# First products of two experts ahead of the turn of x1's second half, with two gates exchanged between VectorE and GpSimd

**Trace summary.** How to read it: one execution, slowest core, us unless ns; L and a number is a source line. 1 busy time by engine, 2 the same in 40 slices (tenths; PEclk the granted TensorE clock), 3 DMA queues, 4 the chain that set the end, 5 groups by cost and what they waited for, 6 DMA issues and landing times.

```text
span 53.7 us, 937 instructions; the slowest of 8 cores (52.9 to 53.7 us)
## 1 busy us (share of the span) xinstructions
PE 48.9 (91%) x304; PEld 38.6 (72%) x304; DVE 37.4 (70%) x88; ACT 35.4 (66%) x62; POOL 27.8 (52%) x46
## 2 busy tenths in 40 slices
PE   4999999999999999999599999999999999998600
PEld 4995272324369999988499888788889989996500
DVE  0000469999759799968678899594999599947700
ACT  4500187999969999967678956619782857952600
POOL 6988970099000059799900009999966665400000
PEclk9999999999999999999999999999999999999999
DMA  0699589995000000000000000000000000000051
GB/s 0 124 307 259 137 270 297 291 313 191 10 0 0 0 12 0 0 0 6 0 6 0 0 0 0 0 0 0 6 0 0 12 0 0 0 0 0 0 145 51
DMA packets 1989, 3.27 MB, mean 61 GB/s; under 512 B 192, under 2 KB 1216, under 8 KB 1984
## 3 DMA queue, kind: packets, MB, share of 16 engines
q1 hardware_dynamic: 1984, 3.22, 21.1%
HBM read 2.95 MB, written 0.26 MB: 60 GB/s over the span
## 4 chain that ended last, share of the span: by engine, by line
PE 76%; DVE 10%; ACT 6%; issue 2%; ACTq 0%; DVEq 0%
PE psD L250 7%; PE psD L292 4%; PE psD L243 3%; PE psD L245 3%; PE psD L244 3%; PE psA L258 3%; DVE conv L751 3%; PE psZ L243 3%; PE psZ L245 3%; PE psC L375 3%; PE psZ L244 3%; DVE conv L736 3%; PE psD L297 2%; PE psA L346 2%; PE psD L308 2%; PE psD L375 2%
## 5 line engine op out<-in xcount | busy, mean ns | idle before, releaser
L250 PE MATMUL psD<-const-float32-0.0 128*128 128x128 f32 x24 | 5.0, 377 | 0.8 <-PEq L1200 0.8
L250 PEld LDWEIGHTS psD<-const-float32-0.0 128*128 128x128 f32 x24 | 4.5, 284 | 0.7 <-issue 0.7
L970 DVE CAST pick_r<-pick 128x1024 fp32r<-128x1024 f32 x1 | 0.8, 755 | 6.1 <-POOL pick L1060 6.1
L553 ACT ACTIVATE conv<-psA,lead 128x512 f32<-128x512 f32 x2 | 1.5, 770 | 4.4 <-PE psA L258 4.4
L1117 POOL TENSOR_TENSOR w_l<-w_raw,w_h 128x768 fp32r<-128x768 f32 x2 | 3.6, 1806 | 0.0
L1081 POOL TENSOR_TENSOR decayed_z_c<-ae,sz_c 128x256 f32<-128x256 f32 x1 | 0.7, 727 | 5.5 <-ACT ae L586 5.5
L660 ACT ACTIVATE s_act<-psC,lead 128x512 f32<-128x512 f32 x4 | 2.8, 689 | 1.1 <-PE psC L245 1.0
L736 DVE SCALAR_TENSOR_TENSOR conv<-psA,lead,conv 128x511 f32<-128x511 f32 (+1 forms) x4 | 3.0, 748 | 0.6 <-ACT conv L553 0.5
L292 PE MATMUL psD<-xconv,wdt_sb 128*128 128x512 f32 x6 | 3.4, 644 | 0.0
L1128 POOL TENSOR_TENSOR h_l<-term,h_h 128x512 fp32r<-128x512 f32 x2 | 2.6, 1303 | 1.4 <-ACT h_h L667 1.4
L1123 POOL TENSOR_TENSOR b_hl<-b_raw,b_hl 9x128 fp32r<-9x128 f32 x1 | 0.4, 448 | 5.4 <-DVE comb L929 5.4
(11 more groups left out here) (251 smaller groups left out, 173.0 us busy)
## 6 DMA issues: line engine op xcount, KB each, us to landing
w_raw<-w_dram SPq DMA_DIRECT2D x3, 384.0 KB, 9.3
w_turned<-w_dram SPq DMA_DIRECT2D x1, 576.0 KB, 8.8
lead<-lead_dram SPq DMA_DIRECT2D x1, 352.0 KB, 3.5
lead<-lead_dram SPq DMA_DIRECT2D x1, 288.5 KB, 4.3
out_dram<-o_tm SPq DMA_DIRECT2D x2, 128.0 KB, 2.1
wdt_sb<-w_dt_dram SPq DMA_DIRECT2D x1, 224.0 KB, 5.4
wout_gate<-w_out_gate_dram SPq DMA_DIRECT2D x1, 132.0 KB, 6.5
wz_sb<-w_z_dram SPq DMA_DIRECT2D x1, 96.0 KB, 4.1
```

Source lines behind the costliest of these rows:

```text
L250: pe.matmul(dst[:, 0:P], nothing, nothing, start=True, stop=True)
```

**Old kernel.**

| | before |
|---|---|
| median of 3 runs (range) | 55.42 us (55.22 to 55.64) |
| the profiled execution | 55.5 us, span 53.7 us |
| spans of the 8 cores | 52.9 to 53.7 us |
| granted TensorE clock, mean per core | 0.979 to 1.0 |
| busy share of the span | PE 91%, DVE 70%, ACT 66%, POOL 52% |
| PE in the chain that ended last | 76% |
| TensorE's wait for something a semaphore names, 26 to 48 us | 0.6 us, once: the turn of the second half, for VectorE's norm |
| an expert product over 256 columns in the chain | 0.12 us |
| ScalarE's table load behind its x1 copy | 1.28 us, from 27.82 us |

**Reference program.**

```python
xz = x @ W_in.T;  x_inner, z = split(xz, 2)
x_conv = silu(depthwise_conv3(x_inner) + conv_b)
dt = softplus(x_conv @ dt_w.T + dt_b);  A_exp = exp(A * dt)
y = cumsum(x_conv * dt * A_exp, axis=1) * A_exp + x_conv * Dp
x1 = layernorm(x + (y * silu(z)) @ W_out.T)

scores = softmax(x1 @ gate_w.T);  combine = top-2 scores, zero elsewhere
y = sum over experts k of combine[:, k] * ((silu(x1 @ W1 + B1) * (x1 @ W3 + B3)) @ W2 + B2)
z = (silu(x1 @ sw1 + sb1) * (x1 @ sw3 + sb3)) @ sw2 + sb2
out = layernorm(x1 + y + z)
```

**Change tried.** On VectorE the gate of C follows C's scan, which now writes in place in PSUM, and the gate of A's last half moves to GpSimd; both halves of A's sums now lie in SBUF. On TensorE one filling matmul is gone, and the turn of the second half comes behind the high products of experts 0 and 1 over the first half. On ScalarE the high part of the first half comes ahead of the reciprocal deviation of the second, and the copy of x1 is gone; GpSimd adds x1h and x1l instead. VectorE compares the scores ahead of the low part of the second half. The weights' turn has another bank (that of expert 1's g product), and experts 4 to 8 swap their two pairs of banks.

```diff
--- before.py
+++ after.py
@@ -105,7 +105,7 @@
         skip_a, skip_c = sb("skip_a", [P, T]), sb("skip_c", [P, HALF])
         decayed_z_a, decayed_z_c = sb("decayed_z_a", [P, T]), sb("decayed_z_c", [P, HALF])
         y_a, y_c = sb("y_a", [P, T]), sb("y_c", [P, HALF])
-        sums_a, sums_c = sb("sums_a", [P, HALF]), sb("sums_c", [P, HALF])
+        sums_a = sb("sums_a", [P, 2, HALF])
 
 
         eps = sb("eps", [P, 1])
@@ -145,17 +145,17 @@
         ps_scores = tuple(bank[:].rearrange("p (c n) -> p c n", c=2)[:, :, P:DS] for bank in (psA, psZ))
         ps_turn = psC[:, 0:HALF], psDC[:, 0:HALF]
         ps_fold_gate, ps_fold = psC[:, 0:NE], psC[:, NE:NE + 2 * DS].rearrange("p (t n) -> p t n", t=2)
-        ps_weights = psDF
+        ps_weights = psA[:, 0:T]
         ps_sum = (psZC[:, 0:HALF], psA[:, T:T + HALF])
         ps_c = (psZA, psA[:, 0:T])
 
-        bank_of = [0, 1, 2, 3] + [2 - k % 2 * 2 for k in range(4, NX)]
+        bank_of = [0, 1, 2, 3] + [k % 2 * 2 for k in range(4, NX)]
         g_banks, u_banks = (psDF, psA[:, 0:T], psC[:], psZC), (psDO, psA[:, T:2 * T], psDC, psZA)
         ps_g, ps_u = [g_banks[b] for b in bank_of], [u_banks[b] for b in bank_of]
         ps_var = psZA[:, 0:2], psA[:, 0:2]
         ps_fin = [ps[:, 0:P] for ps in (ps_g[7], ps_u[7], ps_g[8], ps_u[8])]
 
-        used_before = [0] * 4 + [3, 1] + [k - 1 for k in range(6, NX)]
+        used_before = [0] * 4 + [1, 3] + [k - 1 for k in range(6, NX)]
 
         lead_loaded = [sem("lead_loaded0"), sem("lead_loaded1")]
         wz_loaded, wdt_loaded, wout_loaded = (sem(n + "_loaded") for n in ("wz", "wdt", "wout"))
@@ -406,7 +406,7 @@
             def turn_weights():
                 pe.wait_ge(ident_built, 1)
                 pe.wait_ge(weights_ready, 1)
-                pe.wait_ge(g_silu_done, 1)
+                pe.wait_ge(g_silu_done, 2)
                 for c in range(NCH):
                     last = pe.transpose(ps_weights[:, c * P:(c + 1) * P], comb[:, c, :], ident[:])
                 last.then_inc(weights_turned, 1)
@@ -439,12 +439,8 @@
             def expert_1(k):
 
                 pe.wait_ge(w13_low, k // GROUP + 1)
-                if k == 2:
-                    pe.wait_ge(x1_copied, 1)
                 if k == 3:
                     pe.wait_ge(scores_scaled, 2)
-                if k == 5:
-                    pe.wait_ge(weights_copied, 1)
                 if k > 3:
                     pe.wait_ge(g_silu_done, used_before[k])
                 mm3(ps_g[k], w13_h[:, k, 0], w13_l[:, k, 0], x1h[:], x1l[:]).then_inc(g_ready, 1)
@@ -497,7 +493,6 @@
             combine_totals()
             center_layer_2(1)
             center_layer_2(2)
-            keep_warm_adding_zero(1)
             project_y_a(0)
             project_y_c()
             project_y_a(1)
@@ -505,10 +500,11 @@
             keep_warm(psDF, 3)
             turn_x1(0)
             keep_warm(psDF, 1)
-            turn_x1(1)
             for i in range(2):
                 early_expert_high(0, i)
                 early_expert_high(1, i)
+                if i == 0:
+                    turn_x1(1)
                 early_expert_low(0, i)
                 early_expert_low(1, i)
             expert_1(2)
@@ -605,12 +601,6 @@
                 act.wait_ge(x1_turned, i + 1)
                 act.activation(x1h[:, at], ps_turn[i], ACT.Copy).then_inc(x1_high, 1)
 
-            def copy_x1(i):
-
-                at = slice(i * HALF, (i + 1) * HALF)
-                act.wait_ge(x1_low, i + 1)
-                act.activation(x1T[:, at], ps_turn[i], ACT.Copy).then_inc(x1_copied, 1)
-
             def square_x1():
 
                 act.wait_ge(out_projected, 2)
@@ -694,11 +684,10 @@
             square_x1()
             x1_inv_std(0)
             norm_x1(1)
+            high_x1(0)
             x1_inv_std(1)
-            high_x1(0)
             norm_x1(3)
             high_x1(1)
-            copy_x1(0)
             act.preload_act_table_set("silu_and_others")
             silu_scores()
             expert_silu(0)
@@ -801,21 +790,19 @@
                 dve.wait_ge(term_ready[AF], 1)
                 if i == 1:
                     dve.wait_ge(summed_a, 1)
-                terms = psDO[:, HALVES[i]]
-                cumulate(terms if i else sums_a[:], terms, sums_a[:, HALF - 1:HALF] if i else total[:, 0:1], summed_a)
+                cumulate(sums_a[:, i], psDO[:, HALVES[i]], sums_a[:, 0, HALF - 1:HALF] if i else total[:, 0:1], summed_a)
 
             def cumulate_c():
 
                 dve.wait_ge(term_ready[C], 2)
                 dve.wait_ge(carry_ready, 1)
-                cumulate(sums_c[:], psDC[:, HALVES[1]], ps_carry, summed_c)
-
-            def gate_a_last():
-
-                dve.wait_ge(summed_a, 2)
-                dve.wait_ge(decayed_z_ready, 2)
-                dve.tensor_tensor(y_a[:, HALVES[1]], psDO[:, HALVES[1]], decayed_z_a[:, HALVES[1]],
-                                  ALU.mult).then_inc(y_ready_a[1], 1)
+                cumulate(psDC[:, HALVES[1]], psDC[:, HALVES[1]], ps_carry, summed_c)
+
+            def gate_c():
+
+                dve.wait_ge(summed_c, 1)
+                dve.wait_ge(decayed_z_ready, 1)
+                dve.tensor_tensor(y_c[:], psDC[:, HALVES[1]], decayed_z_c[:], ALU.mult).then_inc(y_ready_c, 1)
 
             def gate_skip_a():
                 dve.wait_ge(silu_done, AO + 1)
@@ -948,6 +935,7 @@
 
             def add_x1():
                 dve.wait_ge(layer_2_done, 2 * NX - 2)
+                dve.wait_ge(x1_copied, 1)
                 dve.tensor_tensor(fin[:, HALVES[0]], ps_sum[0], x1T[:, HALVES[0]], ALU.add).then_inc(fin_ready, 1)
 
             def square_sum():
@@ -986,8 +974,8 @@
             weigh_decay_own()
             cumulate_a(0)
             cumulate_c()
+            gate_c()
             cumulate_a(1)
-            gate_a_last()
             x1_stats(0)
             x1_var(0)
             x1_stats(2)
@@ -998,8 +986,8 @@
             norm_x1(2)
             scale_scores(1)
             low_x1(0)
+            compare_scores()
             low_x1(1)
-            compare_scores()
             choose_two()
             exp_from_silu()
             weigh_choice()
@@ -1085,14 +1073,16 @@
                 pool.wait_ge(z_silu_done, 1)
                 pool.tensor_tensor(decayed_z_a[:], ae[:, AO], sz_a[:], ALU.mult).then_inc(decayed_z_ready, 1)
 
-            def gate_a_first():
-                pool.wait_ge(summed_a, 1)
+            def gate_a(i):
+                pool.wait_ge(summed_a, i + 1)
                 pool.wait_ge(decayed_z_ready, 2)
-                pool.tensor_tensor(y_a[:, HALVES[0]], sums_a[:], decayed_z_a[:, HALVES[0]], ALU.mult).then_inc(y_ready_a[0], 1)
-
-            def gate_c():
-                pool.wait_ge(summed_c, 1)
-                pool.tensor_tensor(y_c[:], sums_c[:], decayed_z_c[:], ALU.mult).then_inc(y_ready_c, 1)
+                pool.tensor_tensor(y_a[:, HALVES[i]], sums_a[:, i], decayed_z_a[:, HALVES[i]], ALU.mult).then_inc(y_ready_a[i], 1)
+
+            def sum_x1():
+
+                pool.wait_ge(x1_low, 1)
+                pool.tensor_tensor(x1T[:, HALVES[0]], x1h[:, HALVES[0]].bitcast(F32), x1l[:, HALVES[0]].bitcast(F32),
+                                   ALU.add).then_inc(x1_copied, 1)
 
             def split_w13_first():
                 pool.wait_ge(w13_loaded[0], 16)
@@ -1134,10 +1124,11 @@
             split_w13_first()
             decay_z_c()
             decay_z_a()
-            gate_a_first()
-            gate_c()
+            gate_a(0)
+            gate_a(1)
             low_w13(1)
             low_w13(2)
+            sum_x1()
             pool.wait_ge(weights_ready, 1)
             low_b2()
             split_w2(0)
```

**Forecast.** TensorE was taken as the bound, running the experts without a wait from 26.86 to near 48 us. 55.42 + 0.4 (second half's later start) + 0.05 gave about 55.85 us, range 55.3 to 56.3.

**Effect.** New time over old: 1.0039, so close to no change.

| | before | after |
|---|---|---|
| median of 20 runs (lowest) | 55.43 us (55.18) | 55.64 us (55.28) |
| ratio of after to before, 95% interval | | 1.0039 (1.0021 to 1.0056) |
| spans of the 8 cores, profiled execution | 52.9 to 53.7 us | 53.2 to 53.5 us |
| granted TensorE clock, mean per core | 0.979 to 1.0 | 0.985 to 0.999 |

The change made the kernel 0.2 us slower, clear of the noise and within 1%.

What follows compares the result with a forecast made beforehand.

Steps and rivals of the forecast that it cites:

- the two places of the cost: A's last gate on GpSimd, ahead of the experts, and the late turn of the second half, inside the expert products.
- The stretch of the experts can only gain by starting earlier: TensorE from 26.86 to near 48 us: no wait, no product removed, so gain only by earlier start, loss from insertions.
- The last gate comes late by 0.34 us, and the norm of chunk 0 by 0.2: GpSimd's gate takes 0.73 instead of 0.42; last output product 24.11 to 24.45, VectorE's norm 25.00 to about 25.2.
- The first expert product gains under 0.1 us: TensorE: first-half products need no second-half turn now and start near 26.8, behind a high part at about 26.3.
- The late turn leaves TensorE idle some 0.25 us, and the second half starts 0.4 us late: Turn near 27.75 instead of 26.70, only four low products (0.5 us) behind it; second half's products near 28.75.
- The table load eats the routing's slack, 0 to 0.2 us: ScalarE's table load ends some 0.7 us later, eating the routing weights' slack ahead of their turn and spread.
- banks and copy: The other banks and the missing copy of x1 end no wait that TensorE had.

**Why the prediction was right, and which of its steps were not.**

Forecast was 55.85 us, slower by 0.4, with "within 1%" the likeliest; measured was 55.64 us against 55.43, slower by 0.2 us (ratio 1.0039, 1.0021 to 1.0056). The direction and the two places of the cost were right; the cost was put at twice its size, and the wide range, 55.3 to 56.3 us, took that in. Times below are distances from the start of A's first scan in the profiled executions.

**The main cause.** The change is slower because A's last gate went to GpSimd. There it takes 0.72 us, on VectorE with one operand in PSUM 0.42 us, and it is the last thing that the output product of the second half (chunks 2 and 3) waits for: that product moved from 3.12 to 3.37 us, with 0.36 us of waiting for GpSimd. With that one gate back on VectorE, fed from PSUM, and everything else as changed, the product started at 3.04 us, the last sum came at 27.12 us instead of 27.43, and the kernel took 55.36 us, no longer slower than the one before (ratio 0.9974, 0.9946 to 1.0003). Undoing the whole exchange of gates gave 0.28 us, no more than that one gate's 0.31, so the other half of it, C's gate ahead of A's last scan, costs nothing.

**"The stretch of the experts can only gain by starting earlier."** Right. The delay was complete, 0.25 us, at expert 2's first product (8.81 to 9.06), and 0.24 at the last sum (27.19 to 27.43). Nothing was added behind it.

**"The last gate comes late by 0.34 us, and the norm of chunk 0 by 0.2."** Right in mechanism, oversized: 0.25 and 0.11 us. The hand-over from GpSimd to TensorE was 0.04 us (the gate ends at 23.88, the product starts at 23.92), where the forecast had put about 0.15. The Trainium skill says in "GPSIMD Engine Reference", section 3.1, that an addition of two inputs with 2048 columns takes 1.96 times as long there as on VectorE; here, with 256 columns and one of VectorE's inputs in PSUM, the ratio was 1.7, 0.72 against 0.42 us. C's gate, which went the other way, ended 0.40 us earlier (2.25 to 1.85), as forecast.

**"The first expert product gains under 0.1 us."** This is the step that failed most: it gained 0.29 us (5.87 to 5.58). Its reason was right, since the product no longer stands behind the second turn. What was wrong was the high part of the first half in front of it: the forecast had it at about 5.3 us, it came at 5.05. Of that, 0.09 us is the norm just named, which was less late than forecast. Most of the rest is an operation that the forecast overlooked: before the change ScalarE had the second reciprocal deviation in front of that high part. It started at 25.87 in the rows of before, was 0.30 us long, ended at 26.17 and kept the high part, whose turn had landed at 25.91, to 26.07. With the turn and that order put back and the gates left as changed, the high part started at 5.18 us behind a turn at the same distance, 4.61, as in the changed kernel; so the new order gave 0.13 us.

**"The late turn leaves TensorE idle some 0.25 us, and the second half starts 0.4 us late."** The idle time is there, some 0.3 us: the last low product went out at 27.74, the next product at 28.11, and its successor only 0.19 us behind it, where 0.12 is the pace. But the second half's products started 0.19 us later (7.37 to 7.56), not 0.4, mostly because the products in front of the turn, and with them the turn (6.61, forecast about 6.76), came earlier than forecast. Taken alone, with the gates as changed, the late turn with ScalarE's new order let the first product start 0.40 us earlier (5.98 to 5.58), and all of that was lost again: the second half's products started 0.07 us later, expert 2 and the last sum 0.13. With the gates as before it cost 0.13 too.

**"The table load eats the routing's slack, 0 to 0.2 us."** It was 0 in the changed kernel: the first spread of the weights was 0.23 us late (13.41 to 13.64), no more than the experts, although the table load did start 0.60 us later. The fourth expert's gate, which the spread waits for, had ended 0.36 us ahead of it before and ended 0.22 ahead of it after. There was little to spare, then: with the turn four products earlier, expert 2 began 0.19 us sooner and the last sum only 0.03, because the fourth gate was then late. What took the slack there was mostly not the table load but GpSimd's new sum of x1, beside which VectorE's subtraction of the best score took 0.74 us instead of 0.19: with the sum moved away from the routing, 0.15 us came back at the last sum and 0.16 at the spread.

**What the forecast didn't price: the filling product.** Left out of the kernel before alone, it gave 0.15 us at the last output product and at the last sum, and 55.33 us (ratio 0.9961, 0.9931 to 0.999). TensorE was the limit there: the gated products of A's first half stood behind it. The whole account at the last sum: 0.28 for the gates, 0.13 for the late turn, 0.17 back from the rest of the change, which the filling product explains, 0.24 us in all. The 0.28 is counted from a kernel without the filler. In the changed kernel TensorE waits 0.36 us for GpSimd's gate, more than the filler took, so keeping the filler there might have cost nothing; that wasn't tried.

**The banks, the missing copy, the sum on GpSimd and the order of the routing** together did nothing that can be measured while gates and turn stood as before: the kernel with only these and the missing filling product had its last sum at 27.02 us, the one that lacked the filling product alone at 27.04. For banks and copy that was the forecast. None of them was tried alone in that place.

**What to carry to other kernels.**

Before an operation moves to a slower engine, ask whether it is the last one that a bound engine waits for: here 0.3 us more on one gate cost 0.3 us at the last sum, while moving the other gate neither cost nor gave anything there. When an order on a third engine changes too (here ScalarE), follow the new order event by event: here an operation that had stood in front was worth 0.13 us, and the forecast had passed it over. And count from an event behind the input loads when two traces are compared: spans that scatter by 0.8 us over the cores gave distances good to 0.03 us.

**What the runs showed of the hardware.**

A VectorE operation with both operands in SBUF waited for a GpSimd operation that reads SBUF beside it; with one operand in PSUM it didn't. The same gate of 256 columns, in the same place beside the same split of weights, took 1.30 us with both operands in SBUF and 0.42 us with one in PSUM. That was 0.85 us at the last sum (27.97 against 27.12); against the kernel before, the ratios were 1.0152 and 0.9974. The gate began while the first of the two split instructions ran, and ended 0.27 us behind that instruction's end at 24.28:

```profile
22.47 1.81 POOL L1115 TENSOR_TENSOR w_l<-w_raw,w_h 128x768 fp32r<-128x768 f32 x1 [0.21 <-ACT w_h L586]
```

The gate with both operands in SBUF and nothing beside it on GpSimd wasn't run; for the next operation both cases are there. In the changed kernel a subtraction of 32 columns took 0.74 us beside GpSimd's sum of x1, from 27.42 to 28.16 where the sum ran from 27.38 to 28.12, and 0.19 us with that sum elsewhere:

```profile
27.38 0.74 POOL L1084 TENSOR_TENSOR x1T<-x1h,x1l 128x256 f32<-128x256 f32 x1
27.42 0.74 DVE L870 SCALAR_TENSOR_TENSOR shifted<-lg,top 128x32 f32<-128x32 f32 x1
```

The Trainium skill has this rule in "SBUF — State Buffer", section "SBUF: two separate sides": a VectorE operation with two SBUF inputs and a GpSimd operation that reads SBUF take one pair of ports in turn, each for the whole instruction. Both measurements agree with it.
